# Attention's transfers: content fetched before the queries' rests, and two buffers for each rounded part and rest

## The diff under test

Each of `rh` and `rl` becomes four tiles, by side and by half, with a semaphore for each, so that ScalarE and GpSimd wait for the sending of the same half of the batch before, instead of that of the half before. Within a fetch the content's six transfers, which came last, are issued before the rest of the queries (side 1, part 1). The transfers and their sizes are the same.

```diff
--- before.py
+++ after.py
@@ -162,8 +162,9 @@
         latents = sb("latents", [128, 4, T], F32R)
         lq, lkv = ([latents[:, 2 * n + i, :] for i in range(2)] for n in range(2))
         rot = [sb(f"rot{i}", [128, 2 * T]) for i in range(2)]
-        rh = [sb(f"rh{i}", [128, 2 * T], F16) for i in range(2)]
-        rl = [sb(f"rl{i}", [128, 2 * T], F16) for i in range(2)]
+
+        rh = [[sb(f"rh{i}{j}", [128, 2 * T], F16) for j in range(2)] for i in range(2)]
+        rl = [[sb(f"rl{i}{j}", [128, 2 * T], F16) for j in range(2)] for i in range(2)]
 
         cf = sb("cf", [128, 2 * T])
         ch, cl = sb("ch", [128, 2 * T], F16), sb("cl", [128, 2 * T], F16)
@@ -251,7 +252,8 @@
         proj_done, proj_read = sem("proj_done"), sem("proj_read")
         content_hi, content_lo, content_out = sem("content_hi"), sem("content_lo"), sem("content_out")
         rope_sum, rope_hi, rope_lo = sem("rope_sum"), sem("rope_hi"), sem("rope_lo")
-        hi_out, lo_out = [sem("hi_out0"), sem("hi_out1")], [sem("lo_out0"), sem("lo_out1")]
+        hi_out, lo_out = ([[sem(f"{n}_out{i}{j}") for j in range(2)] for i in range(2)]
+                          for n in ("hi", "lo"))
         stack_in = [[sem(f"stack_in{half}{i}") for i in range(2)] for half in range(2)]
         rows_done, max_read, mx_ready = sem("rows_done"), sem("max_read"), sem("mx_ready")
         mT_ps, mT_ready, m_in = sem("mT_ps"), sem("mT_ready"), sem("m_in")
@@ -386,25 +388,30 @@
 
                     def send_hi(b, p, half, side):
                         wait(sp, rope_hi, 4 * b + 2 * half + side + 1)
-                        send(p, half, side, rh[side], 0, hi_out[side])
+                        send(p, half, side, rh[side][half], 0, hi_out[side][half])
 
                     def send_lo(b, p, half, side):
                         wait(sp, rope_lo, 4 * b + 2 * half + side + 1)
-                        send(p, half, side, rl[side], 1, lo_out[side])
+                        send(p, half, side, rl[side][half], 1, lo_out[side][half])
+
 
                     def fetch(b, p, half):
                         heads = slice(8 * half, 8 * half + 8)
                         arrived = stack_in[half][p]
-                        for side, dst, rows in ((0, ks[p], ((0, 64), (32,))),
-                                                (1, qs[p], ((0, 32), (64,)))):
-                            for part, out_done in ((0, hi_out), (1, lo_out)):
-                                wait(sp, out_done[side], 16 * (2 * b + half + 1))
-                                src = rope_at(p, side, part)[half]
-                                for r in rows[part]:
-                                    sp.dma_start(dst[r:r + 32, heads, :].rearrange(
-                                                     "p h t -> p (h t)"),
-                                                 src.rearrange("r g n -> r (g n)")
-                                                 ).then_inc(arrived, 16)
+
+                        def rotated(side, part):
+                            out_done = (hi_out, lo_out)[part][side][half]
+                            wait(sp, out_done, 16 * (b + 1))
+                            dst = (ks[p], qs[p])[side]
+                            src = rope_at(p, side, part)[half]
+                            for r in ((0, 64), (32,), (0, 32), (64,))[2 * side + part]:
+                                sp.dma_start(dst[r:r + 32, heads, :].rearrange(
+                                                 "p h t -> p (h t)"),
+                                             src.rearrange("r g n -> r (g n)")
+                                             ).then_inc(arrived, 16)
+                        rotated(0, 0)
+                        rotated(0, 1)
+                        rotated(1, 0)
                         wait(sp, content_out, 32 * (b + 1))
                         for side, dst, parts in ((0, ks[p], (0, 1, 0)), (1, qs[p], (0, 0, 1))):
                             for i, part in enumerate(parts):
@@ -413,6 +420,7 @@
                                 sp.dma_start(dst[96 + 8 * i:104 + 8 * i, heads, :].rearrange(
                                                  "p h t -> p (h t)"),
                                              src).then_inc(arrived, 16)
+                        rotated(1, 1)
 
                     if has[1]:
                         send_lo(k + 1, nxt, 0, 0)
@@ -507,8 +515,8 @@
                     def rest(b, side, half):
                         turn = 4 * b + 2 * half + side
                         wait(pool, rope_hi, turn + 1)
-                        wait(pool, lo_out[side], 16 * (2 * b + half))
-                        pool.tensor_tensor(rl[side][:, :], rot[side][:, :], rh[side][:, :],
+                        wait(pool, lo_out[side][half], 16 * b)
+                        pool.tensor_tensor(rl[side][half][:, :], rot[side][:, :], rh[side][half][:, :],
                                            ALU.subtract).then_inc(rope_lo, 1)
 
                     if k == -2:
@@ -619,8 +627,8 @@
                     def rotary_hi(b, side, half):
                         turn = 4 * b + 2 * half + side
                         wait(act, rope_sum, turn + 1)
-                        wait(act, hi_out[side], 16 * (2 * b + half))
-                        act.activation(rh[side][:, :], rot[side][:, :],
+                        wait(act, hi_out[side][half], 16 * b)
+                        act.activation(rh[side][half][:, :], rot[side][:, :],
                                        ACT.Copy).then_inc(rope_hi, 1)
```

## What the kernel has to compute

```python
kv_c = x @ W_kv                      # 32 wide, RMS-normalised
q_c = x @ W_q                        # 64 wide
k_content, v = heads(kv_c @ W_kdec, 8), heads(kv_c @ W_vdec, 8)
q_content = heads(q_c @ W_qdec, 8)
k_rope = _apply_rope(heads(x @ W_krope, 32), cos, sin)
q_rope = _apply_rope(heads(q_c @ W_qrope, 32), cos, sin)
q = concatenate([q_content, q_rope]); k = concatenate([k_content, k_rope])
attn = softmax(causal(q @ k.T * scale)); out = (attn @ v) @ W_o
...
x = x + out
x = x + experts(_layernorm(x))       # soft mixture, after attention
```

## Where the time went without the edit

| what | us |
|---|---|
| time, median of 3 runs (lowest, highest) | 936.66 (935.01, 938.88) |
| the profiled execution: its time, its span | 941.09, 939.4 |
| busy over the span: PE, DVE, ACT, POOL | 853.4, 744.0, 439.3, 415.5 |
| stretch 48 to 420 us (attention): PE, DVE, ACT, POOL busy | 323.27, 264.51, 214.31, 253.72 |
| stretch 420 to 939 us: PE, DVE, ACT, POOL busy | 503.46, 450.78, 206.74, 133.72 |

### Its profile

One profiled execution on the slowest core, in us unless ns is written; L12 is line 12 of the kernel. 1 busy time (PEld: TensorE's weight loads), 2 busy tenths in 40 slices (PEclk: granted clock), 3 DMA queues, 4 the chain that ended last, 5 costly groups with the idle time before them and its releaser, 6 DMA issues. The chain is left out here.

```text
span 939.4 us, 17383 instructions
## 1 busy us (share of the span) xinstructions
PE 853.4 (91%) x6404; PEld 616.8 (66%) x6404; DVE 744.0 (79%) x1068; ACT 439.3 (47%) x891; POOL 415.5 (44%) x409
## 2 busy tenths in 40 slices
PE   3778889888888888888999999999999999999987
PEld 3666777777777777656566666666566766667753
DVE  6466777777777777555999999999967888988884
ACT  3434666656656566545333333333364444444420
POOL 4656777777777677623555544455510000000000
PEclk9779999999999999999999999999999999999999
DMA  6445444444444444430071000000000000000000
GB/s 164 125 128 170 137 139 142 140 137 141 139 142 139 137 137 138 139 101 1 1 197 32 1 1 1 0 1 1 1 1 1 1 12 12 12 11 1 12 11 23
DMA packets 50990, 66.46 MB, mean 71 GB/s; under 512 B 6745, under 2 KB 39865, under 8 KB 50777
## 3 DMA queue, kind: packets, MB, share of 16 engines
q1 hardware_dynamic: 50010, 65.08, 24.6%
q10 hardware_dynamic: 896, 0.26, 0.2%
HBM read 42.12 MB, written 23.07 MB: 69 GB/s over the span
## 5 line engine op out<-in xcount | busy, mean ns | idle before, releaser
L477 POOL TENSOR_TENSOR e<-e,rden_d 128x1024 f32<-128x1024 f32 x64 | 122.6, 1915 | 120.5 <-DVE rden_d L834 120.5
L616 ACT ACTIVATE pt<-score 128x768 f32<-128x768 f32 x128 | 103.4, 808 | 101.9 <-PE score L1165 91.0
L899 DVE TENSOR_REDUCE mx<-score 128x6 f16<-128x768 f32 x128 | 122.5, 957 | 22.3 <-PE score L1181 22.2
L916 DVE TENSOR_TENSOR prod<-sums,rope 128x512 f32<-128x512 f32 x128 | 87.8, 686 | 56.0 <-PE sums L1150 55.4
L1110 PE MATMUL sums<-e,xn 128*128 128x512 f32 x256 | 121.1, 594 | 1.1 <-DVE raw L870 0.8
L599 ACT ACTIVATE e<-score 128x1024 f32<-128x1024 f32 x64 | 65.5, 1023 | 100.2 <-PE score L1095 100.2
L511 POOL TENSOR_TENSOR rl<-rot,rh 128x512 f16<-128x512 f32 x64 | 74.2, 1159 | 75.1 <-DMA rope_d<-rl 72.6
L494 POOL TENSOR_SCALAR_AFFINE_SELECT pt<-pt 128x512 f32<-128x512 f32 x128 | 80.7, 636 | 45.5 <-ACT pt L616 45.4
L1165 PE MATMUL score<-qs,ks 128*128 128x128 f16 x768 | 65.5, 222 | 22.6 <-DMA qs<-mT 18.3
L839 DVE TENSOR_REDUCE md<-score 128x32 f32<-128x1024 f32 x64 | 78.2, 1222 | 6.0 <-PE score L1086 5.6
L503 POOL TENSOR_TENSOR rot<-prod 128x512 f32<-128x512 f32 x64 | 81.7, 1276 | 0.5 <-DVE prod L916 0.5
(11 more groups left out here) (228 smaller groups left out, 2061.0 us busy)
## 6 DMA issues: line engine op xcount, KB each, us to landing
ks<-rope_d SPq DMA_DIRECT2D x96, 128.0 KB
qs<-rope_d SPq DMA_DIRECT2D x96, 128.0 KB
rope_d<-rh SPq DMA_DIRECT2D x64, 128.0 KB
rope_d<-rl SPq DMA_DIRECT2D x64, 128.0 KB
ks<-content_d SPq DMA_DIRECT2D x96, 32.0 KB
qs<-content_d SPq DMA_DIRECT2D x96, 32.0 KB
content_d<-ch SPq DMA_DIRECT2D x16, 128.0 KB, 4.3
content_d<-cl SPq DMA_DIRECT2D x16, 128.0 KB, 6.0
```

Source lines behind the costliest of these rows:

```text
L477: pool.tensor_tensor(w, w, rden_d[:, u % 2, :].unsqueeze(2) .broadcast_to([128, HALF_E, SLOTS]), ALU.mult).then_inc(scaled, 1)
L616: act.activation(pt[:, (u // 2) % 2, at:at + 2, :], score[:, 0:2, 0:384], ACT.Exp, scale=SCALE).then_inc(exp_done, 1)
L899: dve.tensor_reduce(mx[:, half, :, at:at + 3:2].rearrange("p b e -> p e b"), score[:, 2:4, 0:384].rearrange("p e (b t) -> p e b t", b=3), ...
L916: dve.tensor_tensor(prod[side][:, c % 2], proj_of(9 * b + m).rearrange("p (a t) -> p a t", a=2), rope[:, :, :], ALU.mult).then_inc(proj_re ...
```

## Measured

New time over old: 0.9711, so faster.

The kernel takes 909.3 us (median; 906.03 to 911.26) against 935.84 us before on the same chip: a ratio of 0.9711, with a 95% interval of 0.967 to 0.9752, or about 27 us less.

What follows compares the result with a forecast made beforehand. In the attention no engine was taken as full; transfers seemed to cause TensorE's waits, with SyncE sending late. 936.7 - 10 (content copy) - 5 (maxima's transfer) = 921.7 us, predicted as 922 us, range 906 to 937.

Steps and rivals of the forecast that it cites:

- its 15 us: Forecast gain in the attention: 10 us from TensorE's wait for the content copy, 5 us from its wait for the maxima's transfer.
- The doubled buffers were to give back 10 of the 13.8 us: Attention: doubling frees ScalarE, whose wait of about 2.7 us a batch stands just ahead of the content copy; 10 us back.
- The new order was to bring SyncE 2 to 3 us a batch earlier: Attention fetches: content issues, some 2 us a half, fill the wait for the queries' rest; TensorE sees little directly.
- the needed row: Profile row, attention: SyncE waits 61.3 us for rests it has just sent to land, only 6.6 us for the scores.
- The strongest way to slower: Attention: maxima's small transfer queues behind denser fetch bursts, 1.5 us more in each of 16 batches; 951 us in all.
- the maxima meet less traffic: Attention: with SyncE earlier, the maxima's transfer meets less traffic; about 5 of TensorE's 18.3 us wait come back.
- the waits only move to ScalarE's exponentials: Attention: middle case between gain and the slower case; waits only change place, nothing gained; within 0.5% given 0.19.
- 115 us of waits for a buffer: Attention: idle of ScalarE (42.5 us) and GpSimd (72.6 us) until single buffers are free; nearly all was to go.

## Looking back

### Why the prediction was right and its reasons mostly wrong

The forecast was 922 us, 906 to 937 us, and faster with a chance of 0.73. The time, 909.3 us, lies in the range, near its lower end, and the way was forecast rightly. That the sum came as near as it did is in part luck: of its 15 us, 10 stood on a part of the change that brings nothing alone, and 5 on the part that brought everything. The main cause is SyncE's queue. It issues 34 transfers a batch and stands until its own sends have landed before it fetches them back, and in the kernel before it set the pace of 24.30 us a batch (22.61 us after). The change fills the wait for the queries' rest with the content's six issues: with the order of the fetch changed alone and no buffer added the kernel took 909.85 us against 938.93 us, all of the gain. With the new order kept but the queue made to wait for that rest ahead of the content, it took 942.25 us against 937.26 us. With the old order and single buffers but six issues fewer a batch, it took 907.6 us against 937.26 us. (The kernel before was measured again beside each of these, hence its two values.)

- **The doubled buffers were to give back 10 of the 13.8 us of TensorE's wait for ScalarE's content copy: wrong, this is the step that failed.** The link was seen rightly: with the buffers doubled and the old order, the wait for the content copy disappeared. But the time was 941.43 us against 938.93 us, because TensorE then stood 28.4 us for the content's transfers, 3.3 us before. The buffers let ScalarE and GpSimd run ahead of a queue that was itself the late part. In the whole change the wait for the copy went as well, but the new order alone, with single buffers, took it to 0.7 us. Doubling the rounded parts' buffers alone (942.04 us) and the rests' alone (939.07 us, both against 938.93 us) did nothing either.
- **The new order was to bring SyncE 2 to 3 us a batch earlier, of which TensorE would see little, about 5 us in all: wrong in size by a factor of five.** The whole change was worth 27 us, 1.69 us a batch, and the new order alone all of it (29 us, 24.30 to 22.44 us a batch). The forecast had the needed row: a queue that waits 61.3 us for its own transfers and 6.6 us for compute is late all the time. It then priced the effect by TensorE's named waits for the queue, which were small. They were small because the lateness came to TensorE by another name, through ScalarE's full buffer and the content copy behind it: with the buffers doubled the same lateness stood under the queue's own name, as the 28.4 us above.
- **Why 27 us and not the 52 us by which the wait for rests fell** (61.3 to 9.4 us): on a serial queue other waits fill part of the room. With the whole change its waits for the rounded parts rose by 5.7 us (44.6 to 50.3), those for the content to land from nothing to 6.4 us, and those for the engines by 13.6 us (7.0 to 20.6). 51.9 - 25.7 = 26.2 us are left, near the 27 us measured; this is bookkeeping and proves no cause. With the order alone the engines held the queue for only 7.6 us, so there it still ran late. TensorE has little left to give in either case: in the stretch 100 to 300 us it was busy for 177.5 us before and for 189.5 us after.
- **The strongest way to slower was that the maxima's transfer waits longer in a denser burst: it did not.** TensorE's wait for it fell from 18.3 to 12.3 us. The forecast had it fall by 5 us, about right in size. That the maxima meet less traffic, the reason given, was not tested, and a shorter wait here need not be time gained: with the rounded parts' buffers alone doubled it was 10.4 us, and the kernel took 942.04 us.
- **That the waits only move to ScalarE's exponentials, and nothing is gained: half of it holds for the buffers alone.** They gained nothing, but TensorE's wait moved to the fetches of the content, 28.4 us, and its wait for the exponentials was 0.3 us.
- **The doubled buffers in the change** add nothing that shows: a ratio to the kernel before of 0.9711 (0.967 to 0.9752) with them and 0.9675 (0.963 to 0.972) without. GpSimd's wait of 72.6 us for its buffer vanished, and this cost or brought nothing that shows.

The Trainium skill, in "DMA: Bandwidth & Descriptors", section "Issuing engines are not separate DMA queues", says that the sequencer's time to start a transfer "is usually small relative to the DMA itself". The sizes in the trace before agree: medians of 0.3 to 0.7 us for an issue on this queue, against 4.3 us (median) from the issue of the content's rounded part to its landing. Here the small times counted all the same: with six issues fewer a batch, at about 0.33 us each, the batch became 1.82 us shorter, while the DMA engines were busy for only 0.49 of the attention before. That kernel also moved 192 KB less a batch.

### What to carry to other kernels

Ask of every serial queue, a DMA queue too, whom it waits for. One that waits only for its own transfers and hardly for the engines is likely to set the pace, even if the engines name quite other waits; then count its time, waits included, and put work that is ready into its waits before adding buffers. Before crediting a removed wait, ask which other late part arrives next: here the doubled buffers took away nearly all of 115 us of waits for a buffer. Other waits of the same engines took their place (GpSimd's for the exponentials rose from 36.4 to 88.7 us), and the end did not move.

### What the runs showed of the hardware that was not expected

The time to issue a fetch does not follow its size. In the kernel before the median was 303 ns for the queries' rotations of 128 KB and 295 ns for their content of 32 KB. (The keys' rotations had a median of 421 ns, with a lowest of 302 ns.) Many small transfers are thus dear on a serial queue.

A tiny instruction of VectorE can take as long as what GpSimd has in hand. In the trace after, on the timeline:

```profile
197.96 1.16 POOL L519 TENSOR_TENSOR rl<-rot,rh 128x512 f16<-128x512 f32 x1 [0.23 <-ACT rh L631]
...
198.26 0.87 DVE L944 SCALAR_TENSOR_TENSOR nb<-moments,rstd 128x2 f32<-128x2 f32 x1
```

The 128x2 instruction began inside GpSimd's subtraction and ended with it, at 199.13 us against 199.12. The median of its kind is 0.16 us in the same trace. A second one, the variances, shows it in the mean; the group after:

```profile
L939 DVE TENSOR_SCALAR var<-moments 128x2 f32<-128x2 f32 x32 | 17.0, 533 | 1.1
```

It took 169 ns before, and never over 170. VectorE's busy time rose from 744.0 to 761.8 us for the same work. Each part of the change moves it: 520 ns for the variances with the buffers alone, 463 ns with the order alone. This agrees with the Trainium skill, "SBUF — State Buffer", section "Who interferes with whom", where VectorE and GpSimd share one pair of ports, and the one that comes second can be blocked until the first has finished. No run here isolates it, and no gain or loss of time was traced to it: VectorE was as busy (762.9 us) in the slower kernel with the buffers alone.
